# Another place for the transposes of the value sums in a group of attention heads

## The diff under test

In the slots of groups 1, 2 and 3 of a batch, `ytr` of the group before (`ahead` -1) stands behind the last `pv` step at t = 5. The `ytr` of the slots' own group is gone from slots 0, 1 and 2; that of slot 3 stays at t = 7. In slot 1 the moved step stands ahead of `maxt`, which stands at the same t.

```diff
 SUMS = (
-    [(2, "pv", 0, 0), (2, "pv", 0, 1), (2, "maxt", 2, 0), (3, "maxd", 2, 0), (6, "pv", 0, 2), (6, "pv", 0, 3), (7, "ytr", 0, 0)],
-    [(5, "pv", 0, 0), (5, "pv", 0, 1), (5, "pv", 0, 2), (5, "pv", 0, 3), (5, "maxt", 2, 0), (5, "maxd", 2, 0), (9, "ytr", 0, 0)],
-    [(1, "pv", 0, 0), (1, "pv", 0, 1), (1, "maxt", 2, 0), (4, "maxd", 2, 0), (5, "pv", 0, 2), (5, "pv", 0, 3), (7, "ytr", 0, 0)],
-    [(2, "pv", 0, 0), (2, "pv", 0, 1), (5, "maxt", 2, 0), (5, "pv", 0, 2), (5, "pv", 0, 3), (7, "ytr", 0, 0), (8, "maxd", 2, 0)])
+    [(2, "pv", 0, 0), (2, "pv", 0, 1), (2, "maxt", 2, 0), (3, "maxd", 2, 0), (6, "pv", 0, 2), (6, "pv", 0, 3)],
+    [(5, "pv", 0, 0), (5, "pv", 0, 1), (5, "pv", 0, 2), (5, "pv", 0, 3), (5, "ytr", -1, 0), (5, "maxt", 2, 0), (5, "maxd", 2, 0)],
+    [(1, "pv", 0, 0), (1, "pv", 0, 1), (1, "maxt", 2, 0), (4, "maxd", 2, 0), (5, "pv", 0, 2), (5, "pv", 0, 3), (5, "ytr", -1, 0)],
+    [(2, "pv", 0, 0), (2, "pv", 0, 1), (5, "maxt", 2, 0), (5, "pv", 0, 2), (5, "pv", 0, 3), (5, "ytr", -1, 0), (7, "ytr", 0, 0), (8, "maxd", 2, 0)])
...
-        if G + ahead < NG:
+        if 0 <= G + ahead < NG:
             put[t].append((kind, G + ahead, k))
```

## The computation

```python
x = L0_attn_hidden_states                      # 16 batches x 512 tokens x 256
xn = _layernorm(x, axis=-1)
q = _low_rank_proj(xn, q_a, q_b); k = _low_rank_proj(xn, k_a, k_b)   # 16 heads of 16
v = xn @ v_w.T + v_b
att = softmax(where(causal, q k^T * scale, min))
y = einsum('bhts,bhsd->bhtd', att, v)          # the value sums
x = x + (y.transpose(0, 2, 1, 3).reshape(Bc, Tc, Dc) @ o_w.T + o_b) + _L0_ffn_ref(xn, ...)
```

## Where the time went without the edit

| what | before |
|---|---|
| median of 3 runs (lowest to highest) | 1193.69 us (1191.64 to 1194.41) |
| the profiled execution: its time, its span | 1191.25 us, 1189.5 us |
| busy: TensorE, VectorE, ScalarE, GpSimd | 95%, 83%, 57%, 59% |
| TensorE busy per 40th of the span, attention part | 9 tenths or more in slices 3 to 26 |
| granted TensorE clock | 0.984 of full speed |
| the fourth group's slot of one batch, 316.7 to 329.1 us: TensorE, VectorE, ScalarE busy | 12.40, 10.76, 9.15 us of 12.40 us |

### One profiled run, no edit

The page is one execution under the profiler, slowest core; times in us unless marked ns, Lnnn a source line. Parts: engine busy times, 40 slices in busy tenths (PEclk is TensorE's granted clock), DMA queues, the critical chain, the costliest instruction groups (busy, mean ns, idle before and its releaser), DMA issues. The chain is left out here.

```text
span 1189.5 us, 26372 instructions
## 1 busy us (share of the span) xinstructions
PE 1129.0 (95%) x8558; PEld 812.0 (68%) x8558; DVE 993.2 (83%) x3396; ACT 672.7 (57%) x1334; POOL 706.2 (59%) x1021
## 2 busy tenths in 40 slices
PE   7799999999999999999999998889999999999994
PEld 5456666666566565565665664468899999899994
DVE  5889999989999999999999977889867676777762
ACT  4368778667677667677677665723334233333330
POOL 1335445445445445445445477738888888888884
PEclk9899999999999999999999998999999999999997
DMA  8633454354354253353353353245666656666663
GB/s 167 168 104 88 117 140 113 110 151 114 90 147 127 77 147 106 98 150 105 101 144 107 110 156 115 70 124 107 115 115 130 131 115 115 122 125 131 104 88 45
DMA packets 140380, 139.43 MB, mean 117 GB/s; under 512 B 24908, under 2 KB 132052, under 8 KB 140244
## 3 DMA queue, kind: packets, MB, share of 16 engines
q1 hardware_dynamic: 109540, 102.07, 30.6%
q0 software_dynamic: 24576, 33.57, 17.1%
q10 hardware_dynamic: 6128, 2.11, 0.8%
HBM read 53.22 MB, written 33.55 MB: 73 GB/s over the span
## 5 line engine op out<-in xcount | busy, mean ns | idle before, releaser
L848 DVE CUSTOM_DVE_ANT_0 junk<-bank,rowmask 128x256 bf16<-128x256 f32 (+3 forms) x1024 | 443.6, 483 | 24.0 <-PE bank L1012 19.0
L698 ACT ACTIVATE probs<-bank 128x512 f32<-128x512 f32 x640 | 359.7, 598 | 87.0 <-PE bank L1035 68.0
L585 POOL TENSOR_SCALAR_AFFINE_SELECT probs<-probs 128x256 f32<-128x256 f32 (+1 forms) x640 | 228.6, 366 | 290.0 <-ACT probs L698 283.5
L1035 PE MATMUL bank<-qstk,kstk 98*128 98x256 bf16 (+3 forms) x1024 | 249.0, 305 | 6.2 <-DMA qstk<-maxrow 3.0
L1012 PE MATMUL bank<-kstk,qstk 96*128 96x256 bf16 (+3 forms) x1024 | 247.6, 304 | 5.2 <-DVE rowmax L848 4.3
L1199 POOL DMA_INDIRECT out_rows<-mixed,rows x128 | 211.9, 1656 | 55.1 <-issue 36.6
L1223 ACT ACTIVATE hid<-bank 128x512 f32<-128x512 f32 x128 | 76.3, 598 | 167.1 <-PE bank L1316 139.5
L1057 PE MATMUL bank<-probs,vaug 128*32 128x512 f32 (+3 forms) x2048 | 162.5, 441 | 2.5 <-POOL probs L585 2.5
L1035 PEld LDWEIGHTS bank<-qstk,kstk 98*128 98x128 bf16 x1024 | 79.9, 98 | 113.7 <-issue 43.5
L1334 PE MATMUL bank<-w_hi,hid_hi 128*128 128x256 f32 x512 | 147.3, 288 | 0.0
L1334 PE MATMUL bank<-w_hi,hid_lo 128*128 128x256 f32 x512 | 144.9, 283 | 0.0
(11 more groups left out here) (157 smaller groups left out, 2112.5 us busy)
## 6 DMA issues: line engine op xcount, KB each, us to landing
qstk<-qk_part SPq DMA_DIRECT2D x192, 128.0 KB, 2.5
kstk<-qk_part SPq DMA_DIRECT2D x186, 128.0 KB, 2.8
qstk<-in_L_ffn_w SPq DMA_DIRECT2D x32, 512.0 KB
xln<-in_L_attn_hidden_states SPq DMA_DIRECT2D x16, 512.0 KB, 5.0
xn_rows<-xn SPq DMA_DIRECT2D x16, 512.0 KB, 2.9
xres<-in_L_attn_hidden_states SPq DMA_DIRECT2D x16, 512.0 KB
out_rows<-xres SPq DMA_DIRECT2D x16, 512.0 KB
out_rows<-mixed,rows POOLq DMA_INDIRECT x128
```

The source lines that it names most:

```text
L585: nc.gpsimd.affine_select(out=block, in_=block, compare_op=ALU.is_ge, fill=0.0, base=0, pattern=[[0, len(cols)], [1, P]], channel_multipli ...
L698: nc.scalar.activation(probs[n % 2][:, 512 * k:512 * k + 512], SCORET[k % 2][:], ACT.Exp, scale=SCALE).then_inc(exp_done, 1)
L848: last = nc.vector.tensor_tensor_reduce(out=junk[k % 2][:, col:col + width], in0=SCORE[score_bank(UN * n + k)][:, col:col + width], in1=ro ...
L1035: last = nc.tensor.matmul(SCORET[k % 2][:, col:col + width], kstk[b % 2][0:KS + SHIFT, GH * g + h, P * j:P * j + P], qstk[b % 2][0:KS + SH ...
```

## On the chip

Slower: a run takes 0.85% more time than it did.

The changed kernel takes 1200.83 us (median of 5 runs, 1199.91 to 1203.74) against 1193.37 us (5 runs) for the kernel before: the ratio is 1.0085, 95% interval 1.0063 to 1.0107. The change makes the kernel slower, by 7.5 us going by the medians and by 0.85%, some 10 us, going by the ratio (which is not that of the two medians).

A forecast was written before the change was run, and what follows sets the result against it. The prediction took TensorE to bound the attention part, so only closed gaps count: 1193.7 - 4.2 (first wait) - 1.7 (half the second) = 1187.8 us. It forecast 1188 us, 1183 to 1195 us in 8 of 10 cases.

The forecast's parts named there:

- The step that failed: Attention part: TensorE, nearly gapless, bounds the kernel; the change removes no work and is worth only the gaps it closes.
- The first wait: First group's transposes wait for the copy of the value sums, 2.6 us in ten batches; moved, 4.2 us go.
- The second wait: Second group's transposes wait for the output projection's addition, 2.1 us in ten batches; of 3.4 us, half counted, 1.7 us.
- VectorE in the fourth group's slot: Second division there, 424 + 252 ns, against 10.76 us of work in 12.40 us; three score banks should carry it.
- the strongest counter-case: Fourth slot: VectorE late, TensorE waits for score banks 0.68 us per batch; 1204.6 or about 1199 us; slower: chance 0.13.

## Review

### Why the prediction was wrong

Forecast were 1188 us and a range of 1183 to 1195 us; measured were 1200.83 us for 1193.37 us, with a ratio of 1.0085 (1.0063 to 1.0107).

**The main cause.** The transposes of the second group had cost nothing where they stood, at the end of the second group's slot. Around them TensorE had to wait for other engines anyway, and the four transposes, 0.44 us, ran in that wait. With the second and third group's transposes alone moved, the stretch from the second group's value products to the third group's first ones took 7.66 us without any transposes, against 7.63 us with them. The work taken out came back whole as waits: for the transfer of the row maxima (0.98 us in a batch where it had been 0.55 us), for the row maxima themselves (6.3 us from 200 to 650 us, before 1.8 us) or for ScalarE's exponentials. Passed on from slot to slot, the work was paid at last in the fourth group's slot, where TensorE has no such gap: 8.52 us instead of 8.04 us for the stretch there. That half of the change alone made the kernel slower by 0.62% (0.43 to 0.81%), some 7.4 us, and 0.48 us in 15 batches are 7.2 us.

**The smaller part** is the first group's transposes: they gave back 0.47 us where they had stood and cost 0.81 us where they arrived, behind the second group's value products. Moved alone they made the kernel slower by 0.15% (-0.02 to 0.32%), in executions with a higher granted clock than those of the kernel before (0.984 or more in eight of ten, in one of twenty before); at the same mean clock it was 4 to 5 us, and the trace has 6.2 us over the first fourteen batches. The two halves are not a plain sum: the stretches of a batch grow by 0.60 us with the one, 0.34 us with the other and 0.80 us with both.

**The step that failed** is the first one: that TensorE is nearly gapless, so that the change removes no work, is worth the gaps that it closes, and the place of the work has no price. TensorE's bars hid the gaps. They are as much as 0.38 us long for products that start every 0.22 us, and what waits under an overhang does not show as idle time; the weight loads' rows do show it, 21.3 us of waits for the exponentials in ten batches before and 33.7 us after, though part of such a wait runs beside products. TensorE's rows are busy for 95% of the span before and after, although the kernel became slower; its weight loads for 68% both times. The Trainium skill, "Perfetto Trace Analysis", section "Identifying the Most-Contended Engine", warns that matmul busy time is a poor measure of how close TensorE is to its limit, and names MFU (the share of the peak arithmetic) and the weight loads' share instead. This trace agrees on the matmul busy time.

**The first wait** was to bring 4.2 us, the wait of the first group's transposes for the copy of the value sums, 0.26 us a batch. It went, and the step's own 0.46 us left that place with it; 0.72 us in a batch where both were seen. The stretch, from the first group's last value products to the second group's, gave back 0.47 us. The rest became a wait for ScalarE's exponentials, 0.38 us in one batch looked at, because two score units then followed each other with nothing between them. The gain was lost where the step arrived: behind the second group's value products the same four transposes put the next instruction off by 0.69 us. With this move alone the first stretch lost 6.0 us over the first fourteen batches and the second gained 11.3 us.

**The second wait**, that of the second group's transposes for the output projection's addition, was counted at half of 3.4 us because the transfer of the row maxima might take its place. That was the right wait to look at and the wrong size: not half of the wait but all of it came back, and with it the 0.44 us of the transposes themselves. The transfer's start was also said not to move. In the changed kernel the moved step stands ahead of the maxima's transpose, and the copy that the transfer needs starts 3.14 us after the value products instead of 2.92 us, in each of 12 batches.

**VectorE in the fourth group's slot** was said to carry a second division, and it did: the stretch there grew by 0.48 us, the added transposes take 0.49 us of it on TensorE, and only in one of the 12 batches did TensorE wait for a division there, 1.2 us. The time fell inside the span that the strongest counter-case gave, 1199 to 1204.6 us, but not by its mechanism, which was TensorE waiting there for VectorE by 0.68 us in each batch; that agreement is luck. VectorE does run late in the second group's slot, where the moved division holds up the layer normalisation by 1.0 us on average (it starts 3.62 us after the value products instead of 2.60 us). Its order is not the cause by itself: with the normalisation put first, TensorE's order untouched, the kernel took 1203.77 us for 1190.87 us. The waits for row maxima fell from 10.8 to 2.8 us, and 8.5 us of waits for the division's bank came up. In the changed kernel VectorE stood idle for 0.59 us in front of a division whose input was not there, with the normalisation behind it. The Trainium skill, "PSUM — Partial Sum Buffer", section "Engine vs sequencer instructions", calls the queues of ScalarE and VectorE strictly first in, first out; the trace agrees.

**What is open.** Why the second group's stretch grows in the whole change (0.70 us) about as much as with the first group's transposes alone moved (0.81 us) is shown in part: there the growth came with the old wait for the output projection's addition and no new waits for row maxima, in the whole change with waits for row maxima, and putting the normalisation first only exchanged those for a third wait. Which chain would set the stretch with all of these gone was not measured. That the transfer alone hid the second group's transposes did not hold: with the transfer started earlier, taking them out gave 0.10 us of their 0.44 us on average, with waits for the exponentials and row maxima in their place. And what made the granted clock differ between executions is not shown.

### What to carry to other kernels

Work on the engine that looks full is not equally dear everywhere: ask of each place what the engine would wait for if the work were gone, before counting its move as free. Small steps between two units that alternate with other engines can be the filler that those engines need; test by taking them out of the one place and measuring from a fixed event ahead to a fixed event behind, rather than by idle time. Where the granted clock varies, hold such stretches, and executions at the same clock, against the total times before reading a difference of some tenths of a per cent. And where steps take buffers in turn, moving one changes the neighbour of every later one: with the second group's transposes alone moved, the query projection had to wait for a bank that a division had not emptied, 14.8 us in all, and the kernel took 1211.47 us for 1192.4 us, more than with the whole change.

### What the runs showed of the hardware that was not expected

- The same four transposes take 0.44 us between score products, 0.49 us behind 16 value products and 0.69 us between 32 value products and the maxima's transpose (start to start on TensorE's timeline: 308.94 to 309.38 us; 334.28 to 334.77 us; the maxima's transpose 2.87 us instead of 2.18 us after the value products).
- Two executions with the same instructions up to the first value products reached them 5.8 us apart, with a granted clock of 0.50 in one from 40 to 50 us and 0.85 in the other. In a kernel with a long opening, compare from an event behind it. The clock fell again near the end of the attention part: the same fifteenth batch took 47.20 us at a mean clock of 0.93 in the kernel before, and 42.39 us at 1.00 with the first group's transposes alone moved.
- The early start of the row maxima's transfer, meant only as a probe, made the kernel 0.42% faster (0.23 to 0.61%), some 5 us. The stretches account for 1.7 us of that; the executions also had a higher granted clock, 0.983 to 0.986 for 0.976 to 0.985.
